# The last gate of a graph network: each tile's steps moved ahead of the next tile's sum, and its output stored by another queue

## The chip, the cores and the metric

The kernel runs on one core of one Trainium2 chip. The metric is the device time of one execution in microseconds (us), here the median of a few runs. The engines are PE (TensorE, matmuls), DVE (VectorE), ACT (ScalarE), POOL (GpSimd) and SP (SyncE, which only issues transfers). They run side by side and wait for each other through semaphores.

## The reference

There are 1250 nodes with 512 features and 21250 edges. Two mean-aggregating layers come first, and then a message layer that ends in a gated update of the nodes. The change touches only that update, and of it only the z gate and what follows:

```python
gi = agg @ W_ih.T + b_ih                  # agg: summed messages, 1250x512
gh = h @ W_hh.T + b_hh                    # h: the layer's normalized input
r = sigmoid(i_r + h_r)
z = sigmoid(i_z + h_z)                    # i_z, h_z: the z parts of gi, gh
n = tanh(i_n + r * h_n)
h_new = (1 - z) * n + z * h               # = n + z * (h - n)
bn = gamma * (h_new - run_mean) * rsqrt(run_var + 1e-5) + beta
return x + (h + bn)                       # x: the layer's input before normalizing
```

## The kernel before

The nodes are cut into ten tiles of 128 (NT = 10, the last has 98 nodes). The kernel has one straight program for each engine, and the order of its instructions is the order in which they are written; nothing reorders them. The last three stages go gate by gate, r, n and z, each over all ten tiles.

In the z stage, PE makes for every tile 24 matmuls of 128x512 into a PSUM bank (two banks, used in turn): 12 of the aggregated messages with W_ih (`z_input`) and 12 of h with W_hh, and then counts `z_done`. `z_input(n)` waits until the bank's earlier tile has been read (`z_sum`). The tiles 0 and 1 have their `z_input` ahead of the loop.

What the other engines do with tile n, with the semaphore that each counts up:

- DVE: `tb = bank + bz_b` (`z_sum`, line 1193), the bias sum.
- ACT: `tb = sigmoid(tb)` (`z_gate`, line 708).
- SP: loads h into `te` (line 401) and x + h into `tf` (line 404) from two stashes in HBM.
- POOL: `td = te - rn` (`z_diff`, line 479, h - n) and `tf = tf + B_b` (`z_base`, line 482).
- DVE, in `z_finish(n)`: `tb = tb*td` (`z_mul`, line 1178), `tb = tb + rn` (line 1181), `tb = tb*G_b` (line 1182), `tc = tb + tf` (`z_out`, line 1186).
- SP: stores `tc` to the output (line 407; line 410 for the last tile).

`rn` holds n of all tiles, `G_b` is gamma over the root of the variance, and `B_b` is beta less the scaled mean. `tb`, `tc`, `td`, `te` and `tf` have two buffers each. DVE finishes a tile one turn late:

```python
for n in range(NT):
    dve.wait_ge(S["z_done"], n + 1)
    ...
    dve.tensor_tensor(tb[n % 2][:, :], bank[n % 2], bz_b[:, :], ALU.add).then_inc(S["z_sum"], 1)
    if n:
        z_finish(n - 1)
z_finish(NT - 1)
```

Of the kernel before, what the change touches and what calls it, by code (L numbers as in the profile page):

```python
# [5 lines left out]
P = 128  # L6
# [95 lines left out]
def build_gnn(nc, x, src, dst, edge_attr, Wl0, bl0, Wr0, Wl1, bl1, Wr1, W1, b1, W2, b2, W_ih, W_hh,  # L102
# [9 lines left out]
    with ExitStack() as ctx:  # L112
# [104 lines left out]
        def inside(at, nbytes):  # L217
# [77 lines left out]
            h2_made p_done p_made xh_made h_stored xh_stored bias_loaded bias_sqrt  # L295
            u_lo u_whole sums_made
            racc_zero passed gate again R_all RT_hi RT_lo diag_made cntb_done cntb_out agg_done agg_f agg_hi agg_lo
            r_done r_sum r_made n_done n_hn n_mul n_bias n_sum n_made z_done z_sum z_gate z_diff z_mul
            z_base z_out dve_chain pool_chain gate_bias n_bias_loaded""".split()
        S = {n: ctx.enter_context(nc.semaphore("s_" + n)) for n in names}  # L300
        of_edges = "keys_made ea_T ea_hi ea_lo q_done m_in m_hi m_lo apart_made hot_made summed R_out R_T R_added".split()
# [25 lines left out]
        @block.sync  # L327
        def _(sp):

            sp.wait_ge(S["idx_zero"], 2)  # L330
            for t, a in ((dst_i, dst), (src_i, src)):
                sp.dma_start(t[:, 0, :], a[0:P * P].rearrange("(t p) -> t p", p=P)).then_inc(S["idx_loaded"], 16)
                sp.dma_start(t[0:FULL - P, 1, :], a[P * P:FULL * P].rearrange("(t p) -> t p", p=P))\
                  .then_inc(S["idx_loaded"], 16)

            sp.dma_start(dst_i[FULL - P:FULL - P + 1, 1, P - TAIL:P], dst[FULL * P:E].unsqueeze(0))\
              .then_inc(S["idx_loaded"], 16)
            sp.dma_start(src_i[FULL - P:FULL - P + 1, 1, :], src[E - P:E].unsqueeze(0)).then_inc(S["idx_loaded"], 16)
            sp.dma_start(real_i[0:FULL - P, :], dst[P * P:FULL * P].rearrange("(t p) -> t p", p=P))\
              .then_inc(S["idx_loaded"], 16)  # L340
            sp.dma_start(real_i[FULL - P:FULL - P + 1, :], dst[E - P:E].unsqueeze(0)).then_inc(S["idx_loaded"], 16)

            def stage_weights(w):
                if STAGED.index(w):

                    sp.wait_ge(S["tr_pe"], LAST_JOB[STAGED[STAGED.index(w) - 1]] + 1)
                rows_of = weight_rows[w]
                sp.dma_start(stage[:, :, 0:rows_of.shape[1]], rows_of.rearrange("(b p) k -> p b k", p=P))\
                  .then_inc(S["staged"], 16)

            sp.wait_ge(S["idx_loaded"], 16 * 8)
            sp.wait_ge(S["const"], 1)
            sp.dma_start(xt[:, 0:NT - 1, :], x[0:(NT - 1) * P, :].rearrange("(n p) d -> p n d", p=P))\
              .then_inc(S["x_loaded"], 16)
            sp.dma_start(xt[0:LAST, NT - 1, :], x[(NT - 1) * P:N, :]).then_inc(S["x_loaded"], 16)
            stage_weights("Wl0")
            sp.wait_ge(S["x_loaded"], 32)
            for t, a in ((bl0_b, bl0), (bl1_b, bl1), (b1_b, b1), (G_b, run_var), (B_b, beta)):
                sp.dma_start(t[:, :], a.partition_broadcast(P)).then_inc(S["bias_loaded"], 16)
            sp.dma_start(b2col[:, :], b2.rearrange("(k p) -> p k", p=P), allow_slow_non_contiguous=True)\  # L360
              .then_inc(S["bias_loaded"], 16)
            for w in STAGED[1:5]:
                stage_weights(w)
            stage_weights("W2")
            sp.wait_ge(S["x1_made"], NT)
            for t, a in ((br_b, b_ih[0:D]), (bz_b, b_ih[D:2 * D]), (za[0], b_hh[0:D]), (za[1], b_hh[D:2 * D])):
                sp.dma_start(t[:, :], a.partition_broadcast(P)).then_inc(S["gate_bias"], 16)
            stage_weights("hh_r")
            for n in range(NT):
                sp.wait_ge(S["xh_made"], n + 1)  # L370
                sp.dma_start(xh_stash[:, n, :], xt[:, n, :]).then_inc(S["xh_stored"], 16)

            with sp.Fori(0, passes(sp)) as w:
                sp.wait_ge(S["again"], w + 1)
                sp.sem_inc(S["gate"], 1)
                for q in range(NQUAD):
                    if q >= EB:
                        sp.wait_ge(S["ea_T"], q - EB + 1)
                    j = min(4, FULL - 4 * q)
                    e = 4 * q * P  # L380
                    sp.dma_start(ea[q % EB][:, 0:j, :], edge_attr[e:e + j * P, :].rearrange("(j p) k -> p j k", p=P))\
                      .then_inc(ea_loaded[q % EB], 16)
                    if q == NQUAD - 1:
                        sp.dma_start(ea[q % EB][:, j, :], edge_attr[E - P:E, :]).then_inc(ea_loaded[q % EB], 16)
                sp.sem_inc(S["passed"], 1)
            stage_weights("ih_r")

            sp.wait_ge(S["RT_lo"], 6)
            for t, a in ((bin_b, b_ih[2 * D:3 * D]), (bhn_b, b_hh[2 * D:3 * D]),
                         (td[0], gamma), (td[1], run_mean)):  # L390
                sp.dma_start(t[:, :], a.partition_broadcast(P)).then_inc(S["n_bias_loaded"], 16)
            for w in ("ih_n", "hh_n", "ih_z", "hh_z"):
                stage_weights(w)

            for n in range(NT):
                size = P if n < NT - 1 else LAST
                if n >= 2:
                    sp.wait_ge(S["z_diff"], n - 1)
                else:
                    sp.wait_ge(S["n_made"], NT - 1 + n)  # L400
                sp.dma_start(te[n % 2][:, :], h_stash[:, n, :]).then_inc(h_loaded[n % 2], 16)
                if n >= 2:
                    sp.wait_ge(S["z_out"], n - 1)
                sp.dma_start(tf[n % 2][:, :], xh_stash[:, n, :]).then_inc(xh_loaded[n % 2], 16)
                if n >= 1:
                    sp.wait_ge(S["z_out"], n)
                    sp.dma_start(out[(n - 1) * P:n * P, :], tc[(n - 1) % 2][:, :])\
                      .then_inc(out_stored[(n - 1) % 2], 16)
            sp.wait_ge(S["z_out"], NT)
            sp.dma_start(out[(NT - 1) * P:N, :], tc[(NT - 1) % 2][0:LAST, :]).then_inc(out_stored[(NT - 1) % 2], 16)  # L410
            for j in range(2):
                sp.wait_ge(out_stored[j], 16 * (NT // 2))

# [2 lines left out]
        def _(pool):  # L416
# [55 lines left out]
                pool.tensor_tensor(ta[n % 2][:, :], ta[n % 2][:, :], bin_b[:, :], ALU.add).then_inc(S["n_bias"], 1)  # L472

            for n in range(NT):
                pool.wait_ge(S["n_made"], n + 1)
                pool.wait_ge(h_loaded[n % 2], 16 * (n // 2 + 1))
                if n >= 2:
                    pool.wait_ge(S["z_mul"], n - 1)
                pool.tensor_tensor(td[n % 2][:, :], te[n % 2][:, :], rn[:, n, :], ALU.subtract)\
                    .then_inc(S["z_diff"], 1)  # L480
                pool.wait_ge(xh_loaded[n % 2], 16 * (n // 2 + 1))
                pool.tensor_tensor(tf[n % 2][:, :], tf[n % 2][:, :], B_b[:, :], ALU.add).then_inc(S["z_base"], 1)

# [2 lines left out]
        def _(act):  # L486
# [219 lines left out]
            for n in range(NT):  # L706
                act.wait_ge(S["z_sum"], n + 1)
                act.activation(tb[n % 2][:, :], tb[n % 2][:, :], ACT.Sigmoid).then_inc(S["z_gate"], 1)


        @block.vector
        def _(dve):
            chain = [0]

            def link(ins):
                chain[0] += 1
                ins.then_inc(S["dve_chain"], 1)
                dve.wait_ge(S["dve_chain"], chain[0])
# [453 lines left out]
            lo_part("hh_z", 3)  # L1172


            def z_finish(n):
                dve.wait_ge(S["z_gate"], n + 1)
                dve.wait_ge(S["z_diff"], n + 1)
                dve.tensor_tensor(tb[n % 2][:, :], tb[n % 2][:, :], td[n % 2][:, :], ALU.mult)\
                   .then_inc(S["z_mul"], 1)
                dve.wait_ge(S["z_mul"], n + 1)  # L1180
                link(dve.tensor_tensor(tb[n % 2][:, :], tb[n % 2][:, :], rn[:, n, :], ALU.add))
                link(dve.tensor_tensor(tb[n % 2][:, :], tb[n % 2][:, :], G_b[:, :], ALU.mult))
                dve.wait_ge(S["z_base"], n + 1)
                if n >= 2:
                    dve.wait_ge(out_stored[n % 2], 16 * (n // 2))
                dve.tensor_tensor(tc[n % 2][:, :], tb[n % 2][:, :], tf[n % 2][:, :], ALU.add)\
                   .then_inc(S["z_out"], 1)

            for n in range(NT):
                dve.wait_ge(S["z_done"], n + 1)  # L1190
                if n >= 2:
                    dve.wait_ge(S["z_out"], n - 1)
                dve.tensor_tensor(tb[n % 2][:, :], bank[n % 2], bz_b[:, :], ALU.add).then_inc(S["z_sum"], 1)
                if n:
                    z_finish(n - 1)
            z_finish(NT - 1)


        @block.tensor
# [347 lines left out]
```

## Time and profile before

| | us |
|---|---|
| median of 3 runs (812.09 to 813.32) | 813.12 |
| the profiled execution, its whole time | 812.15 |
| its span, first to last instruction | 810.2 |
| first to last z bias sum in it | 752.93 to 799.17 |
| issue of its last output store | 807.49 |

The span is what the trace shows; 1.95 us of the profiled execution lie around it. In rows of a timeline the numbers are the start and the duration in us, then the engine, the line and the operation, out<-in; a bracket holds the engine's idle time just before and what ended it. A row with SPq or ACTq is the issue of a transfer by that engine.

### The profile page before, as it was taken

How to read it: one execution, taken by the hardware profiler on the slowest of the kernel's cores; microseconds unless marked ns; L12 is line 12 of the kernel's file. 1: busy time of each engine (PE TensorE's matmuls, PEld its weight loads, DVE VectorE, ACT ScalarE, POOL GpSimd, SP SyncE). 2: the span in 40 equal slices, each digit the busy share in tenths (PEclk: the TensorE clock that was granted, in tenths of full speed). 3: DMA queues.
4: the chain of work that ended last, by engine and by line, in shares of the span. 5: the costliest groups of instructions: out<-in, count | busy, mean ns of one | idle time of the engine just before them, and what ended most of it. 6: DMA issues, size and time to landing. Idle time of an engine off the chain costs nothing.

```text
span 810.2 us, 10330 instructions
## 1 busy us (share of the span) xinstructions
PE 739.6 (91%) x3461; PEld 578.4 (71%) x3461; DVE 567.1 (70%) x1053; ACT 331.5 (41%) x628; POOL 232.2 (29%) x232
## 2 busy tenths in 40 slices
PE   4467889999999998979999999999999899999994
PEld 2144446888888886867777777777778688788883
DVE  6799997565523545658999999999956442323677
ACT  8553101111220002427888888888833412112110
POOL 1000000000000002347777777777300000345254
PEclk9999999999999999999999999999999999999997
DMA  7111000100020212668888888888511010111234
GB/s 231 22 53 52 1 0 2 53 1 2 0 91 27 93 29 83 230 227 261 262 261 259 249 253 251 246 245 249 191 53 53 0 53 1 53 52 32 97 126 133
DMA packets 55926, 92.70 MB, mean 114 GB/s; under 512 B 5476, under 2 KB 27224, under 8 KB 55870
## 3 DMA queue, kind: packets, MB, share of 16 engines
q0 software_dynamic: 13360, 43.79, 17.5%
q1 hardware_dynamic: 38222, 40.38, 16.2%
q10 hardware_dynamic: 4288, 7.80, 2.7%
q8 instruction: 32, 0.52, 0.3%
q14 instruction: 24, 0.20, 0.1%
HBM read 81.53 MB, written 10.42 MB: 113 GB/s over the span
## 4 chain that ended last, share of the span: by engine, by line
PE 71%; DVE 14%; issue 11%; DMA 2%; DVEq 1%; ACT 1%; POOL 1%; SPq 0%; ACTq 0%; POOLq 0%
PE ps L1240 28%; PE ps L1378 5%; PE ps L1380 5%; PE ps L1391 5%; PE ps L1379 5%; PE ps L1392 5%; PE ps L1325 3%; PE ps L1324 3%; DVE hot_k L838 3%; PE ps L1233 3%; PE ps L1464 3%; PE ps L1367 2%; DVE hot_b L837 2%; DVE AT L851 2%; PE ps L1260 1%
## 5 line engine op out<-in xcount | busy, mean ns | idle before, releaser
L456 POOL DMA_INDIRECT gathered<-p_table,srcI x167 | 158.1, 946 | 67.6 <-issue 50.0
L443 POOL TENSOR_TENSOR xt<-x,h 128x512 f32<-128x512 f32 x10 | 13.1, 1323 | 330.9 <-ACT h L585 330.9
L1004 DVE TENSOR_TENSOR ps<-ps,gathered 128x1024 f32<-128x1024 f32 x84 | 101.9, 1213 | 1.1 <-PE ps L1380 1.1
L1012 DVE SCALAR_TENSOR_TENSOR m_lo<-ps,m_hi 128x1024 fp32r<-128x1024 f32 x84 | 100.6, 1198 | 0.0
L605 ACT ACTIVATE m_hi<-ps 128x1024 fp32r<-128x1024 f32 x84 | 85.5, 1018 | 7.1 <-DVE ps L1004 5.7
L1260 PE MATMUL ps<-hot_k,hot_b 128*128 128x320 f16 x166 | 51.3, 339 | 29.9 <-DVE hot_k L838 29.3
L1325 PE MATMUL ps<-u_lo,AT 128*128 128x512 f32 x200 | 77.8, 389 | 0.0
L1324 PE MATMUL ps<-u_hi,AT 128*128 128x512 f32 x200 | 77.8, 389 | 0.0
L1378 PE MATMUL ps<-W1b_hi,eaT_hi 128*128 128x512 f32 x167 | 73.1, 438 | 0.9 <-DVE m_lo L1012 0.7
L1391 PE MATMUL ps<-m_hi,hot 128*128 128x512 f32 x167 | 66.1, 396 | 0.8 <-DVE m_lo L1012 0.8
L1380 PE MATMUL ps<-W1b_hi,eaT_lo 128*128 128x512 f32 x167 | 66.0, 395 | 0.0
L1379 PE MATMUL ps<-W1b_lo,eaT_hi 128*128 128x512 f32 x167 | 65.9, 395 | 0.0
L1392 PE MATMUL ps<-m_lo,hot 128*128 128x512 f32 x167 | 65.8, 394 | 0.0
L1260 PEld LDWEIGHTS ps<-hot_k,hot_b 128*128 128x128 f16 x166 | 15.7, 100 | 65.3 <-DVE hot_k L838 37.0
L1240 PE MATMUL ps<-slotA_hi,hT_hi 128*128 128x512 f32 x152 | 61.0, 401 | 0.9 <-DVE hT_lo L794 0.9
L1240 PE MATMUL ps<-slotA_hi,hT_lo 128*128 128x512 f32 x152 | 59.4, 391 | 0.0
L1240 PE MATMUL ps<-slotA_lo,hT_hi 128*128 128x512 f32 x152 | 59.2, 390 | 0.0
L611 ACT ACTIVATE apart<-iota,dstR 128x128 f32<-128x128 f32 x167 | 57.8, 395 | 1.4
L470 POOL TENSOR_TENSOR ta<-ta,rn 128x512 f32<-128x512 f32 x10 | 12.9, 1294 | 142.5 <-DVE ta L1165 142.5
L838 DVE TENSOR_SCALAR hot_k<-iota,keyA 128x320 f16<-128x320 f16 x166 | 49.8, 300 | 0.0
L1240 PE MATMUL ps<-slotB_hi,hT_hi 128*128 128x512 f32 x120 | 48.2, 401 | 0.0
L1240 PE MATMUL ps<-slotB_hi,hT_lo 128*128 128x512 f32 x120 | 46.8, 390 | 0.0
(241 smaller groups left out, 1630.7 us busy)
## 6 DMA issues: line engine op xcount, KB each, us to landing
ea<-in_edge_attr SPq DMA_DIRECT2D x41, 256.0 KB, 4.4
stage<-in_L_gnn_W_hh SPq DMA_DIRECT2D x3, 1024.0 KB, 5.3
stage<-in_L_gnn_W_ih SPq DMA_DIRECT2D x3, 1024.0 KB, 5.3
gathered<-p_table,srcI POOLq DMA_INDIRECT x167, 4.2
h_stash<-h ACTq DMA_DIRECT2D x10, 256.0 KB, 4.6
p_table<-va ACTq DMA_DIRECT2D x10, 256.0 KB, 3.5
xh_stash<-xt SPq DMA_DIRECT2D x10, 256.0 KB, 8.7
te<-h_stash SPq DMA_DIRECT2D x10, 256.0 KB, 2.9
```

The source lines that it names most:

```text
L456: pool.indirect_dma_start(out=gathered[b][:, j * D:(j + 1) * D], out_offset=None, in_=p_table[:, :], in_offset=bass.IndirectOffsetOnAxis(a ...
L605: act.activation(m_hi[n % MB][:, 0:w], psQ[n % QB][:, 0:w], ACT.Relu).then_inc(S["m_hi"], 1)
L1004: dve.tensor_tensor(psQ[n % QB][:, 0:k], psQ[n % QB][:, 0:k], gathered[n % GB][:, 0:k], ALU.add)\
L1012: dve.scalar_tensor_tensor(m_lo[n % MB][:, 0:w], psQ[n % QB][:, 0:w], 0.0, m_hi[n % MB][:, 0:w].bitcast(f32), ALU.max, ALU.subtract).then_ ...
L1240: last = pe.matmul(o, lhs[a](kc), rhs[b](kc), start=start and kc == 0 and p == 0, stop=stop and kc == KC - 1 and p == 2)
L1324: pe.matmul(o, AT[:, s, n * P:(n + 1) * P].bitcast(f32r), u_hi[:, s, :], start=s == 0, stop=False)
L1325: last = pe.matmul(o, AT[:, s, n * P:(n + 1) * P].bitcast(f32r), u_lo[:, s, :], start=False, stop=s == NT - 1)
L1378: pe.matmul(o, hi[:, e], W1b_hi[:, :], start=True, stop=False)
L1379: pe.matmul(o, hi[:, e], W1b_lo[:, :], start=False, stop=False)
L1380: last = pe.matmul(o, lo[:, e], W1b_hi[:, :], start=False, stop=True)
L1391: pe.matmul(psR, h, m_hi[n % MB][:, j * D:(j + 1) * D], start=i == 0 and j == 0, stop=False)
L1392: last = pe.matmul(psR, h, m_lo[n % MB][:, j * D:(j + 1) * D], start=False, stop=i == PAIRS_OF[g] - 1 and j == tiles_of(n) - 1)
```

## The change

DVE now also computes h - n, in `z_diff`: for tile 0 ahead of the loop, and for tile n+1 behind the bias sum of tile n. It finishes tile n in the same turn, ahead of the bias sum of tile n+1. For the last tile, two pieces are computed in earlier turns: `bhn_b = rn[9]*G_b` in the turn of tile 2 (the buffer is free by then), and in the turn of tile 8, in `z_ahead`, `td = td*G_b` and `tf = tf + bhn_b`; behind the last gate only the multiplication and the addition of `tf` are left. ACT issues the output stores, SP only the loads, and POOL keeps only `tf + B_b`.

```diff
@@ SP
             for n in range(NT):
-                size = P if n < NT - 1 else LAST
...
                 sp.dma_start(tf[n % 2][:, :], xh_stash[:, n, :]).then_inc(xh_loaded[n % 2], 16)
-                if n >= 1:
-                    sp.wait_ge(S["z_out"], n)
-                    sp.dma_start(out[(n - 1) * P:n * P, :], tc[(n - 1) % 2][:, :])\
-                      .then_inc(out_stored[(n - 1) % 2], 16)
-            sp.wait_ge(S["z_out"], NT)
-            sp.dma_start(out[(NT - 1) * P:N, :], tc[(NT - 1) % 2][0:LAST, :]).then_inc(out_stored[(NT - 1) % 2], 16)
@@ POOL
             for n in range(NT):
-                pool.wait_ge(S["n_made"], n + 1)
-                pool.wait_ge(h_loaded[n % 2], 16 * (n // 2 + 1))
-                if n >= 2:
-                    pool.wait_ge(S["z_mul"], n - 1)
-                pool.tensor_tensor(td[n % 2][:, :], te[n % 2][:, :], rn[:, n, :], ALU.subtract)\
-                    .then_inc(S["z_diff"], 1)
                 pool.wait_ge(xh_loaded[n % 2], 16 * (n // 2 + 1))
                 pool.tensor_tensor(tf[n % 2][:, :], tf[n % 2][:, :], B_b[:, :], ALU.add).then_inc(S["z_base"], 1)
@@ ACT
                 act.activation(tb[n % 2][:, :], tb[n % 2][:, :], ACT.Sigmoid).then_inc(S["z_gate"], 1)
+                size = P if n < NT - 1 else LAST
+                act.wait_ge(S["z_out"], n + 1)
+                act.dma_start(out[n * P:n * P + size, :], tc[n % 2][0:size, :]).then_inc(out_stored[n % 2], 16)
@@ DVE
+            def z_diff(n):
+                dve.wait_ge(S["n_made"], n + 1)
+                dve.wait_ge(h_loaded[n % 2], 16 * (n // 2 + 1))
+                dve.tensor_tensor(td[n % 2][:, :], te[n % 2][:, :], rn[:, n, :], ALU.subtract)\
+                   .then_inc(S["z_diff"], 1)
+            def z_ahead(n):
+                dve.wait_ge(S["z_diff"], n + 1)
+                dve.tensor_tensor(td[n % 2][:, :], td[n % 2][:, :], G_b[:, :], ALU.mult).then_inc(S["z_scaled"], 1)
+                dve.wait_ge(S["z_base"], n + 1)
+                dve.wait_ge(S["z_new"], 1)
+                dve.tensor_tensor(tf[n % 2][:, :], tf[n % 2][:, :], bhn_b[:, :], ALU.add).then_inc(S["z_scaled"], 1)
+            z_diff(0)
+            for n in range(NT):
+                dve.wait_ge(S["z_done"], n + 1)
+                if n >= 2:
+                    dve.wait_ge(S["z_out"], n - 1)
+                dve.tensor_tensor(tb[n % 2][:, :], bank[n % 2], bz_b[:, :], ALU.add).then_inc(S["z_sum"], 1)
+                if n + 1 < NT:
+                    z_diff(n + 1)
                 dve.wait_ge(S["z_gate"], n + 1)
                 dve.wait_ge(S["z_diff"], n + 1)
+                if n == NT - 1:
+                    dve.wait_ge(S["z_scaled"], 2)
                 dve.tensor_tensor(tb[n % 2][:, :], tb[n % 2][:, :], td[n % 2][:, :], ALU.mult)\
                    .then_inc(S["z_mul"], 1)
                 dve.wait_ge(S["z_mul"], n + 1)
+                if n < NT - 1:
+                    link(dve.tensor_tensor(tb[n % 2][:, :], tb[n % 2][:, :], rn[:, n, :], ALU.add))
+                    link(dve.tensor_tensor(tb[n % 2][:, :], tb[n % 2][:, :], G_b[:, :], ALU.mult))
+                    dve.wait_ge(S["z_base"], n + 1)
                 if n >= 2:
                     dve.wait_ge(out_stored[n % 2], 16 * (n // 2))
                 dve.tensor_tensor(tc[n % 2][:, :], tb[n % 2][:, :], tf[n % 2][:, :], ALU.add)\
                    .then_inc(S["z_out"], 1)
+                if n == 2:
+                    dve.tensor_tensor(bhn_b[:, :], rn[:, NT - 1, :], G_b[:, :], ALU.mult).then_inc(S["z_new"], 1)
+                if n == NT - 2:
+                    z_ahead(NT - 1)
-            for n in range(NT):
-                dve.wait_ge(S["z_done"], n + 1)
...
-                if n:
-                    z_finish(n - 1)
-            z_finish(NT - 1)
```

## Rows read from the trace of the kernel before

**Rows 1.** The chain that ended last, 750 to 811 us: its shares by line.
```profile
by line: PE ps L1240 80.7%; DVE tb L1178 4.0%; DVE tc L1186 3.1%; DVE tb L1181 2.3%; DVE tb L1182 2.3%; issue 1.9%; DVE tb L1193 0.1%
749.94 49.20 PE ps L1240 x217
```

**Rows 2.** Busy us (count) of PE, PEld, DVE, ACT, POOL by stretch; clock, DMA, GB/s.
```profile
749.90:799.20 49.30, 49.23 (x218) 40.44 (x216) 35.23 (x42) 5.69 (x9) 22.67 (x16) 1.00 0.36 118
799.20:810.20 11.00, 0.00 (x0) 0.00 (x0) 8.06 (x9) 0.63 (x1) 3.35 (x3) 0.63 0.34 114
```

**Rows 3.** Timeline behind the last matmul: DVE, POOL and SP.
```profile
799.17 0.69 DVE L1193 TENSOR_TENSOR tb<-ps,bz_b 128x512 f32<-128x512 f32 x1 [0.69 <-PE ps L1240]
799.78 0.68 DVE L1178 TENSOR_TENSOR tb<-tb,td 128x512 f32<-128x512 f32 x1
...
801.81 1.26 POOL L479 TENSOR_TENSOR td<-te,rn 128x512 f32<-128x512 f32 x1 [2.19 <-issue]
801.94 1.68 DVE L1186 TENSOR_TENSOR tc<-tb,tf 128x512 f32<-128x512 f32 x1
803.54 1.74 DVE L1178 TENSOR_TENSOR tb<-tb,td 128x512 f32<-128x512 f32 x1
...
...
806.77 0.69 DVE L1186 TENSOR_TENSOR tc<-tb,tf 128x512 f32<-128x512 f32 x1
807.49 0.38 SPq L410 DMA_DIRECT2D out<-tc  x1
```

**Rows 4.** Timeline of DVE: the first tiles, and the bias sum of tile 8.
```profile
752.93 0.69 DVE L1193 TENSOR_TENSOR tb<-ps,bz_b 128x512 f32<-128x512 f32 x1 [3.33 <-PE ps L1240]
755.65 0.69 DVE L1193 TENSOR_TENSOR tb<-ps,bz_b 128x512 f32<-128x512 f32 x1 [2.03 <-PE ps L1240]
756.25 0.68 DVE L1178 TENSOR_TENSOR tb<-tb,td 128x512 f32<-128x512 f32 x1
756.97 0.69 DVE L1181 TENSOR_TENSOR tb<-tb,rn 128x512 f32<-128x512 f32 x1
757.70 0.69 DVE L1182 TENSOR_TENSOR tb<-tb,G_b 128x512 f32<-128x512 f32 x1
758.43 0.69 DVE L1186 TENSOR_TENSOR tc<-tb,tf 128x512 f32<-128x512 f32 x1
761.09 0.69 DVE L1193 TENSOR_TENSOR tb<-ps,bz_b 128x512 f32<-128x512 f32 x1 [1.97 <-PE ps L1240]
...
793.73 0.69 DVE L1193 TENSOR_TENSOR tb<-ps,bz_b 128x512 f32<-128x512 f32 x1 [1.44 <-PE ps L1240]
```

**Rows 5.** Timelines of POOL and DVE where both work.
```profile
751.87 1.29 POOL L482 TENSOR_TENSOR tf<-tf,B_b 128x512 f32<-128x512 f32 x1
762.47 1.78 POOL L479 TENSOR_TENSOR td<-te,rn 128x512 f32<-128x512 f32 x1 [9.32 <-DVE tb L1178]
763.14 1.67 DVE L1182 TENSOR_TENSOR tb<-tb,G_b 128x512 f32<-128x512 f32 x1
```

**Rows 6.** Timelines of ACT's gate and of SP's transfers, tile 1 and loads of tile 2.
```profile
756.37 0.63 ACT L708 ACTIVATE tb<-tb 128x512 f32<-128x512 f32 x1 [2.09 <-DVE tb L1193]
759.53 0.43 SPq L401 DMA_DIRECT2D te<-h_stash  x1
760.00 0.45 SPq L404 DMA_DIRECT2D tf<-xh_stash  x1
```

**Rows 7.** Transfers: issue durations by line (ns, min/median/max), and us to landing (last number).
```profile
L591 ACTq DMA_DIRECT2D p_table<-va x10: 326/334/722, 325.5 to 357.5; - x10
te<-h_stash SPq DMA_DIRECT2D x10, 256.0 KB, 2.9
tf<-xh_stash SPq DMA_DIRECT2D x10, 256.0 KB, 3.0
out<-tc SPq DMA_DIRECT2D x9, 256.0 KB, 2.0
h_stash<-h ACTq DMA_DIRECT2D x10, 256.0 KB, 4.6
```

More of the change, by code:

```diff
@@ L297, in build_gnn @@
             racc_zero passed gate again R_all RT_hi RT_lo diag_made cntb_done cntb_out agg_done agg_f agg_hi agg_lo
-            r_done r_sum r_made n_done n_hn n_mul n_bias n_sum n_made z_done z_sum z_gate z_diff z_mul
+            r_done r_sum r_made n_done n_hn n_mul n_bias n_sum n_made z_done z_sum z_gate z_diff z_mul z_new z_scaled
             z_base z_out dve_chain pool_chain gate_bias n_bias_loaded""".split()
@@ L1172, in _ @@
             lo_part("hh_z", 3)
-            def z_finish(n):
-                dve.wait_ge(S["z_gate"], n + 1)
-                dve.wait_ge(S["z_diff"], n + 1)
[L1178 to L1182, printed above, removed]
+            def z_diff(n):
[4 more added lines that the diff above has]
+            def z_ahead(n):
+                dve.wait_ge(S["z_diff"], n + 1)
+                dve.tensor_tensor(td[n % 2][:, :], td[n % 2][:, :], G_b[:, :], ALU.mult).then_inc(S["z_scaled"], 1)
                 dve.wait_ge(S["z_base"], n + 1)
[L1184 to L1187, printed above, removed]
+                dve.wait_ge(S["z_new"], 1)
+                dve.tensor_tensor(tf[n % 2][:, :], tf[n % 2][:, :], bhn_b[:, :], ALU.add).then_inc(S["z_scaled"], 1)
+            z_diff(0)
             for n in range(NT):
@@ L1193, in _ @@
                 dve.tensor_tensor(tb[n % 2][:, :], bank[n % 2], bz_b[:, :], ALU.add).then_inc(S["z_sum"], 1)
-                if n:
-                    z_finish(n - 1)
-            z_finish(NT - 1)
+                if n + 1 < NT:
+                    z_diff(n + 1)
+                dve.wait_ge(S["z_gate"], n + 1)
+                dve.wait_ge(S["z_diff"], n + 1)
+                if n == NT - 1:
+                    dve.wait_ge(S["z_scaled"], 2)
+                dve.tensor_tensor(tb[n % 2][:, :], tb[n % 2][:, :], td[n % 2][:, :], ALU.mult)\
+                   .then_inc(S["z_mul"], 1)
+                dve.wait_ge(S["z_mul"], n + 1)
+                if n < NT - 1:
[3 more added lines that the diff above has]
+                if n >= 2:
+                    dve.wait_ge(out_stored[n % 2], 16 * (n // 2))
+                dve.tensor_tensor(tc[n % 2][:, :], tb[n % 2][:, :], tf[n % 2][:, :], ALU.add)\
+                   .then_inc(S["z_out"], 1)
+                if n == 2:
+                    dve.tensor_tensor(bhn_b[:, :], rn[:, NT - 1, :], G_b[:, :], ALU.mult).then_inc(S["z_new"], 1)
+                if n == NT - 2:
+                    z_ahead(NT - 1)
         @block.tensor
```

## The prediction

> **What bounds the kernel now.** I read the chain that ended last, then busy time by stretch, then the timelines of DVE, POOL, ACT and SP over the z stage, and last the transfers.
>
> The chain shows that through the z stage only PE matters: 49.20 us of matmuls without a gap, up to 799.14 [rows 1]. In that stretch DVE is busy 35.23 of 49.30 us [rows 2]; its bias sums wait for PE and come as fast as PE makes tiles, at 761.09 for tile 2 and at 793.73 for tile 8, which is 32.64 us for six tiles, 5.44 a tile [rows 4]. Behind the last matmul the chain is DVE's alone: no PE, 0.63 us of ACT, 8.06 us of DVE [rows 2]. From the last bias sum at 799.17 to the issue of the last store at 807.49 there are 8.32 us [rows 3]. That tail can be shortened; the 49 us ahead of it can't, but they have 14 us in which DVE could do more.
>
> In the tail the reader is to see three things [rows 3]. DVE finishes tile 8 first: from 799.78 to 803.54, 3.76 us, while the gate of tile 9 has long been ready. Then come the four steps of tile 9, of which the first takes 1.74 us. And two of these steps are long because POOL works at the same time.
>
> **What the steps cost.** A free step behind a wait on the one before starts 0.72 to 0.73 us after it, and a step that waits for nothing starts 0.60 us after it: 755.65, 756.25, 756.97, 757.70, 758.43 [rows 4]. A step lasts 0.69. ACT's sigmoid starts 0.72 after the bias sum's start and takes 0.63 [rows 6]; DVE behind it I take 0.03 later, as ACT is behind DVE, so 1.38 after the bias sum's start.
>
> Where POOL works too, they take turns: POOL's step, 1.29 us by itself, takes 1.78, and the next DVE step 1.67 in place of 0.69 [rows 5]. So one POOL step costs DVE 0.98 us. The Trainium skill (SBUF — State Buffer, section SBUF: two separate sides) has it that a DVE instruction with two SBUF inputs and a GpSimd instruction that reads SBUF exclude each other for a whole instruction. By that the price could be 1.29 and not 0.98, the first rival below.
>
> **The tail after.** Behind the last bias sum: 1.38 to the multiplication, 0.72 to the addition, 0.69 for it, 0.03 to the store's issue: 2.82 us against 8.32, if the bias sum stays at 799.17. The 5.50 are made up so: finishing tile 8 leaves the tail, -3.76; two steps less, -1.46; no POOL step beside tile 9, -1.05 (803.54 to 806.77 is 3.23 [rows 3], the same three starts free 2.18 [rows 4]); and the sigmoid, which the finish of tile 8 hid, now shows, +0.77 (1.38 less 0.61). These add up to -5.50.
>
> **The price: a fuller DVE.** Each turn now has six steps and waits for its own sigmoid. Bias sum at 0, difference at 0.60, multiplication at 1.38, then 2.10, 2.83, 3.56, and the next turn may begin 0.60 later: 4.16 us. POOL's one step left in a turn adds 0.98: SP issues `tf(n)` when `tc` of tile n-2 is done, it lands 3.0 us later [rows 7], and that falls into DVE's multiplications and additions of the next turn. So a turn is 5.14, under PE's 5.44. In before, two POOL steps ran in a turn; the one that goes to DVE costs 0.60 and no longer 0.98.
>
> But DVE starts behind. The first two bias sums are ready 2.72 us apart (752.93 and 755.65 [rows 4]), as their `z_input` was done ahead, and now tile 0 is finished in between. Tile 1: 752.93 + 4.16 = 757.09, late by 1.44. Tile 2: 762.23 (ready 761.09). Tile 2 has the extra product for `bhn_b`, 0.60, so tile 3 is at 767.97 (ready 766.53). From there DVE wins 0.30 a turn: 773.11, 778.25, 783.39, 788.53 and 793.67, and at tile 8 it again waits for PE at 793.73. PE doesn't feel it: a bank is wanted one whole turn later, and the lateness never exceeds 1.5 us.
>
> The turn of tile 8 has `z_ahead`, two steps that wait for nothing late, 1.20. So the last bias sum is at 793.73 + 5.14 + 1.20 = 800.07, late by 0.90. The gain is 5.50 - 0.90 = 4.60: last store issued at 802.89, span 805.6, the execution 807.55. Its own time before, 812.15, is 0.97 under the median, so the median comes to 808.5.
>
> Between no lateness (5.50, 807.6) and the values below I take 0.90, since the collision with POOL recurs wherever both work.
>
> **What I cost at nothing.** `te(9)`: `tc` of tile 6 is done at 783.39 + 3.56 + 0.98 + 0.69 = 788.62, SP then issues `tf(8)` and, 0.45 later, this load at 789.1; with 2.9 us to land [rows 7] it is there at 792.0, while its difference starts at 793.73 + 0.60 = 794.33. Without that cover each us late would be a us on the last bias sum. `tf(9)`: `tc` of tile 7 is done at 788.53 + 5.23 = 793.76, the load has landed at 796.8, and POOL, with 1.78 at most, is done by 798.6; `z_ahead` adds it at 793.73 + 5.14 + 0.60 = 799.47, with 0.9 to spare. SP's issues (0.43 and 0.45 [rows 6]) have no stores between them any more. The differences of tiles 0 and 1 lie in DVE's idle time, 3.33 us ahead of tile 0's bias sum [rows 4]. The wait on `z_new` is six turns old.
>
> ACT's store waits for `z_out`, and behind it on ACT stands the next sigmoid. The next bias sum ends 0.60 after `z_out` at the earliest; the issue takes 0.33 on ACT, at most 0.72 [rows 7]. With 0.72 every late turn would be 0.15 longer (0.03 + 0.72 - 0.60), eight turns 1.2: gain 3.4. The last landing: SP's stores take 2.0, ACT's to the stash 4.6 beside much other traffic [rows 7]. Between 0 and +2.6 I take 0, the nearest being a store of the same tile in the same quiet stretch.
>
> **The rivals.**
>
> *POOL holds DVE for its whole step.* Then each turn costs 4.16 + 1.29 = 5.45 and nothing is won back: the last bias sum is at 757.09 + 8 x 5.45 + 0.60 + 1.20 = 802.49, the gain 5.50 - 3.32 = 2.2, the median 810.9. For it: POOL's free 1.29. Against: the blocked DVE step beside a POOL step that had waited was 1.67 [rows 5], not 1.98. The Trainium skill's rule named above is this mechanism. Chance 0.08.
>
> *ACT's store is dear.* A long issue ahead of the sigmoid or a slower landing: gain 2.0 to 3.4, median 809.7 to 811.1. For it: 0.72 and 4.6 were seen. Against: both were in stretches with other transfers. Chance 0.09.
>
> *DVE becomes the bound (slower).* If DVE loses two steps' worth to POOL in each turn (the price 1.96), a turn is 6.12, the last bias sum 757.09 + 8 x 6.12 + 1.80 = 807.85, the store at 810.67, 3.2 later than now: 816.3. It decides from a turn of 5.72 on: (807.49 - 2.82 - 1.80 - 757.09)/8. For it: DVE runs with 0.30 us to spare. Against: half of POOL's steps are gone. Chance 0.04. A turn of about 5.6 to 5.8 would leave the time within the bound of no change: 0.04.
>
> *The forecast* (gain 3.5 to 5.5): 0.75.
>
> **How the numbers follow.** A measurement of this kernel tells 0.2%, 1.6 us, from no change. The forecast and the first two rivals are faster: 0.92. Same 0.04, slower 0.04. The range reaches from 806.8 (the whole 5.50, and 0.8 for the runs' own spread) to 811.1, the first two rivals' end.
>
> **What would show it.** In the profile after: bias sums of tiles 1 to 8 about 5.14 us apart and hardly waiting for PE until tile 8; nine differences of DVE directly behind bias sums; in each turn one DVE step of about 1.67; the last bias sum near 800.1; from it to ACT's last store 2.8 us; span 805.6. It would be wrong if turns are over 5.44, if ACT's sigmoids start later than 0.03 us after the bias sum's end, or if `tf + bhn_b` waits for POOL.

## The result, and the profile after

The changed kernel takes 808.66 us in the median of 6 runs (805.93 to 809.71), against 813.08 for 6 runs of the kernel before (812.09 to 814.22): a ratio of 0.9949, 95% interval 0.9933 to 0.9964. That is 4.4 us less, where 4.6 were forecast, and the time forecast was 808.5. In a later set of runs on one chip the ratio was 0.9947 (0.9929 to 0.9964).

The profiled execution took 809.43, its span is 807.6, and that is 2.0 us above the span that was forecast, though the stage itself went as computed. So one measure serves for all that follows: **the stage**, from the start of the first z bias sum to the issue of the last output store. Before, it is 807.49 - 752.93 = 54.56 us [rows 3, 4].

First DVE's timeline after, in the turns of tiles 3 and 4 and behind them (columns as in the rows of before; the line numbers are those of the changed kernel: L1184 the bias sum, L1168 the difference, L1191, L1195, L1196 and L1200 the four steps, L1174 and L1177 the two steps ahead):

```profile
754.85 0.69 DVE L1184 TENSOR_TENSOR tb<-ps,bz_b 128x512 f32<-128x512 f32 x1 [2.71 <-PE ps L1249]
...
769.28 0.68 DVE L1184 TENSOR_TENSOR tb<-ps,bz_b 128x512 f32<-128x512 f32 x1
769.88 0.68 DVE L1168 TENSOR_TENSOR td<-te,rn 128x512 f32<-128x512 f32 x1
770.65 0.69 DVE L1191 TENSOR_TENSOR tb<-tb,td 128x512 f32<-128x512 f32 x1
771.38 0.69 DVE L1195 TENSOR_TENSOR tb<-tb,rn 128x512 f32<-128x512 f32 x1
772.11 0.69 DVE L1196 TENSOR_TENSOR tb<-tb,G_b 128x512 f32<-128x512 f32 x1
772.83 1.67 DVE L1200 TENSOR_TENSOR tc<-tb,tf 128x512 f32<-128x512 f32 x1
774.42 0.68 DVE L1184 TENSOR_TENSOR tb<-ps,bz_b 128x512 f32<-128x512 f32 x1
...
779.33 0.69 DVE L1184 TENSOR_TENSOR tb<-ps,bz_b 128x512 f32<-128x512 f32 x1 [0.66 <-PE ps L1249]
...
795.65 0.69 DVE L1184 TENSOR_TENSOR tb<-ps,bz_b 128x512 f32<-128x512 f32 x1 [0.21 <-PE ps L1249]
...
799.23 1.66 DVE L1200 TENSOR_TENSOR tc<-tb,tf 128x512 f32<-128x512 f32 x1
800.81 0.68 DVE L1174 TENSOR_TENSOR td<-td,G_b 128x512 f32<-128x512 f32 x1
801.41 0.68 DVE L1177 TENSOR_TENSOR tf<-tf,bhn_b 128x512 f32<-128x512 f32 x1
802.01 0.68 DVE L1184 TENSOR_TENSOR tb<-ps,bz_b 128x512 f32<-128x512 f32 x1
803.38 0.69 DVE L1191 TENSOR_TENSOR tb<-tb,td 128x512 f32<-128x512 f32 x1 [0.69 <-ACT tb L695]
804.11 0.69 DVE L1200 TENSOR_TENSOR tc<-tb,tf 128x512 f32<-128x512 f32 x1
```

A turn with a POOL step in it takes 774.42 - 769.28 = 5.14 us, as forecast, and shows the one long step, 1.67. The last bias sum comes 802.01 - 754.85 = 47.16 behind the first (before 46.24 [rows 3, 4]), late by 0.92 (forecast 0.90), and it waits for nobody: DVE came to it late by itself. Behind it are only two steps (before, [rows 3], eight).

The timelines of ACT, SP and POOL around the last tiles:

```profile
800.92 0.34 ACTq L698 DMA_DIRECT2D out<-tc  x1
802.72 0.63 ACT L695 ACTIVATE tb<-tb 128x512 f32<-128x512 f32 x1 [5.71 <-DVE tb L1184]
804.84 0.58 ACTq L698 DMA_DIRECT2D out<-tc  x1
...
795.47 0.32 SPq L403 DMA_DIRECT2D tf<-xh_stash  x1
...
793.59 1.31 POOL L469 TENSOR_TENSOR tf<-tf,B_b 128x512 f32<-128x512 f32 x1 [4.07 <-DMA tf<-xh_stash]
798.85 1.49 POOL L469 TENSOR_TENSOR tf<-tf,B_b 128x512 f32<-128x512 f32 x1 [3.96 <-DMA tf<-xh_stash]
```

The last store is issued at 804.84, 2.83 behind the last bias sum (forecast 2.82), and the stage is 804.84 - 754.85 = 49.99, 4.57 less than before. POOL's last step waits for a load that SP issued at 795.47 and that took 3.4 to land; it begins at 798.85 and lengthens the step of DVE at 799.23. The store's issue at 800.92 is over long before the sigmoid at 802.72. In all ten turns the sigmoid starts 0.71 to 0.73 behind the start of its bias sum (0.72 before), so the new wait on ACT holds nothing up.

Busy time by stretch, the z matmuls and what follows (columns as in [rows 2]):

```profile
752.00:801.10 49.10, 49.05 (x217) 40.29 (x215) 43.62 (x57) 5.69 (x9) 13.21 (x9) 1.00 0.44 133
801.10:807.60 6.50, 0.00 (x0) 0.00 (x0) 2.98 (x5) 0.63 (x1) 0.00 (x0) 0.78 0.21 71
```

DVE's work behind the matmuls fell from 8.06 us [rows 2] to 2.98; it now has 43.62 us of work under 49 us of matmuls.

**Where the other 2 us are.** The first z bias sum is at 754.85 and not at 752.93, though nothing that the change touches runs in the first 740 us. The busy time by stretch shows TensorE's granted clock (third number from the end) lower in two stretches. First the profiled execution of the changed kernel above, then a second one of the same kernel, whose first z bias sum is at 751.11:

```profile
360.00:380.00 20.00, 14.99 (x57) 11.61 (x57) 12.86 (x15) 10.37 (x22) 14.47 (x16) 0.74 0.82 243
632.00:636.00 4.00, 3.99 (x10) 3.13 (x11) 0.00 (x0) 0.00 (x0) 0.00 (x0) 0.50 0.00 0
```

```profile
360.00:380.00 20.00, 15.26 (x61) 11.98 (x62) 13.78 (x16) 11.18 (x24) 14.80 (x16) 0.83 0.84 249
632.00:636.00 4.00, 4.00 (x22) 3.28 (x21) 0.69 (x1) 1.33 (x2) 0.00 (x0) 1.00 0.00 0
```

Ahead of both stretches PE has waited for some us. From 632 to 636 the first execution gets 10 matmuls done, at the lower of PE's two clocks (0.50 is 1.2 GHz), and the second 22, at the full one. The profiled execution of the kernel before lies between them, with 15 matmuls at a mean of 0.64:

```profile
632.00:636.00 4.00, 4.00 (x15) 3.18 (x15) 0.35 (x1) 0.00 (x0) 0.00 (x0) 0.64 0.00 0
```

PE's timeline has the first matmul behind this wait, in the kernel before, in the first execution of the changed kernel and in the second:

```profile
631.04 0.47 PE L1240 MATMUL ps<-slotC_hi,RT_hi 128*128 128x512 f32 x1 [3.53 <-DVE RT_lo L1102]
632.01 0.77 PE L1249 MATMUL ps<-slotC_hi,RT_hi 128*128 128x512 f32 x1 [3.53 <-DVE RT_lo L1092]
630.88 0.47 PE L1249 MATMUL ps<-slotC_hi,RT_hi 128*128 128x512 f32 x1 [3.53 <-DVE RT_lo L1092]
```

From there to the first z bias sum it is 121.89, 122.84 and 120.23 us, in the order of the clocks from 632 to 636. So of the 1.92 us between the two kernels' first z bias sums 0.97 arise ahead of this point and 0.95 behind it, and neither by the change. The stage lies behind all that and is at full clock. In it the two executions of the changed kernel agree to 0.01 us (49.99 and, below, 49.98), where whole times spread over 2 to 5 us.

### The profile page after: what moved, and what is told of

It reads as the page before. It is cut to its first block, busy times and chain, and to the rows that moved or that the text cites. A ratio compares the mean times of both kernels' runs of the same rounds, so it can differ in the third digit from the quotient of the medians.

```text
span 807.6 us, 10332 instructions
## 1 busy us (share of the span) xinstructions
PE 740.9 (92%) x3461; PEld 579.1 (72%) x3461; DVE 571.0 (71%) x1064; ACT 331.4 (41%) x628; POOL 218.0 (27%) x222
## 4 chain that ended last, share of the span: by engine, by line
PE 70%; DVE 14%; issue 11%; DMA 2%; DVEq 1%; ACT 1%; POOL 1%; SPq 0%; ACTq 0%; POOLq 0%
PE ps L1249 28%; PE ps L1387 5%; PE ps L1389 5%; PE ps L1388 5%; PE ps L1400 5%; PE ps L1401 5%; PE ps L1334 3%; PE ps L1333 3%; DVE hot_k L828 3%; PE ps L1473 3%; PE ps L1242 3%; DVE hot_b L827 2%; PE ps L1376 2%; DVE AT L841 2%; PE ps L1269 1%
```

## The experiments

Each is the changed kernel with one thing undone, moved or added, except the halves, which are added to the fold ahead of them, and the last, which starts from the kernel before. "Stage" is from its one profiled execution, "ratio" from timed runs against the kernel before on the same chip. Only two ratios, with the difference back on POOL and with the stores back at their old place, have intervals clear of the changed kernel's 0.9933 to 0.9964; what tells the others apart is the stage.

**The two steps ahead, undone.** The last tile has its four steps again:

```diff
-                if n < NT - 1:
-                    link(... rn ...); link(... G_b ...); dve.wait_ge(S["z_base"], n + 1)
+                link(... rn ...); link(... G_b ...); dve.wait_ge(S["z_base"], n + 1)
-                if n == NT - 2:
-                    z_ahead(NT - 1)
```

> The z stage is measured from the start of the first z bias sum to the issue of the last output store: 54.56 us before (752.93 to 807.49), 49.99 with the change (754.85 to 804.84). This kernel is the changed one without the two steps ahead: the last tile has its four steps behind the gate again. Theory: the two steps taken from the tail are worth 1.46, but made ahead they also delay the last bias sum by 0.92, so leaving them out costs only 0.54: stage 50.5, last bias sum on time 46.2 us after the first. Rival: the two steps are worth their full 1.46, stage 51.4, as the last bias sum is late for another reason (the POOL step alone) and stays late. In time: 0.5 or 1.4 us above the changed kernel's 808.7, so 809.2 or 810.1.

Measured: last bias sum at 46.24 (on time), stage 50.53, ratio 0.9957 (0.9940 to 0.9973). DVE's timeline of its end:

```profile
797.32 1.66 DVE L1197 TENSOR_TENSOR tc<-tb,tf 128x512 f32<-128x512 f32 x1
799.19 0.69 DVE L1184 TENSOR_TENSOR tb<-ps,bz_b 128x512 f32<-128x512 f32 x1 [0.20 <-PE ps L1242]
...
802.76 0.69 DVE L1197 TENSOR_TENSOR tc<-tb,tf 128x512 f32<-128x512 f32 x1
```

The last bias sum waits for PE, 0.20, so it isn't late. The two steps less are worth 0.54 and not 1.46: what they take from the tail, they mostly give back as lateness.

**The difference, back on POOL.**

```diff
-            z_diff(0)
...
-                if n + 1 < NT:
-                    z_diff(n + 1)
@@ POOL
+                pool.wait_ge(S["n_made"], n + 1)
+                pool.wait_ge(h_loaded[n % 2], 16 * (n // 2 + 1))
+                if n >= 2:
+                    pool.wait_ge(S["z_mul"], n - 1)
+                pool.tensor_tensor(td[n % 2][:, :], te[n % 2][:, :], rn[:, n, :], ALU.subtract)\
+                    .then_inc(S["z_diff"], 1)
```

> The changed kernel with h - n back on POOL, all else as changed. By the working of the prediction a POOL step costs DVE 0.98 and a difference on DVE 0.60: a turn would be 4.16 + 2 x 0.98 = 6.12, DVE the bound, the stage 57.7, slower than before (about 816). Rival: the difference on DVE lies in the time in which DVE waits for the sigmoid anyway (bias sum at 0, multiplication at 1.38), and POOL's difference, which would run right behind its bias step, falls into the same gap: a turn stays near 5.14, the stage at 50.0 to 50.5, the time within 0.5 us of the changed kernel's. Then that part of the change is worth nothing here.

Measured: stage 53.16, last bias sum at 50.33 (late by 4.1), ratio 0.9991 (0.9978 to 1.0003). Neither number came: it lies between. DVE's timeline in the turn of tile 6:

```profile
784.20 0.68 DVE L1189 TENSOR_TENSOR tb<-ps,bz_b 128x512 f32<-128x512 f32 x1
785.58 1.65 DVE L1194 TENSOR_TENSOR tb<-tb,td 128x512 f32<-128x512 f32 x1 [0.70 <-ACT tb L701]
787.26 0.69 DVE L1198 TENSOR_TENSOR tb<-tb,rn 128x512 f32<-128x512 f32 x1
787.99 1.66 DVE L1199 TENSOR_TENSOR tb<-tb,G_b 128x512 f32<-128x512 f32 x1
789.69 1.66 DVE L1203 TENSOR_TENSOR tc<-tb,tf 128x512 f32<-128x512 f32 x1
791.27 0.68 DVE L1189 TENSOR_TENSOR tb<-ps,bz_b 128x512 f32<-128x512 f32 x1
```

Without a difference of its own DVE's multiplication still comes 1.38 behind the bias sum, since it waits for the sigmoid: on DVE the difference is free. On POOL it isn't: this turn has three long steps and takes 7.07 us, the turn before it none, 4.17. Over the stage DVE has 11 steps over 1 us, against 7 with the change. Of POOL's eight differences in the stage three fall into the sigmoid's wait and cost nothing; the other five each lengthen a step of DVE, by 0.96 to 0.98. So moving the difference to DVE brings 3.2 us of the stage, and without it the change could hardly be told from no change.

**The stores, back at their place on SP's queue.**

```diff
                 sp.dma_start(tf[n % 2][:, :], xh_stash[:, n, :]).then_inc(xh_loaded[n % 2], 16)
+                if n >= 1:
+                    sp.wait_ge(S["z_out"], n)
+                    sp.dma_start(out[(n - 1) * P:n * P, :], tc[(n - 1) % 2][:, :])...
...                                # behind the loop, the last tile's
@@ ACT: no stores
```

> The changed kernel with the output stores issued by SP at their old place, behind the loads of the next tile, all else as changed. Theory: the load of h for tile n+1 then stands behind the store of tile n-1 on SP, but the difference of tile n+1 is wanted right behind the bias sum of tile n: DVE waits in each turn until a load issued 0.4 us after the output of tile n-1 has landed (about 3 us). A turn is 6.9 to 7.9 us, DVE the bound, the stage 64 to 70 us, the time 823 to 829: slower than before. Rival: who issues a store matters only by its issue time, 0.34 us, off the path: stage within 0.5 of 49.99.

Measured: stage 72.28, turns of 7.6 to 9.1 behind the first (4.17), ratio 1.0218 (1.0191 to 1.0246), median 829.86. Its timeline, SP and DVE:

```profile
764.59 0.34 SPq L406 DMA_DIRECT2D out<-tc  x1
764.97 0.44 SPq L400 DMA_DIRECT2D te<-h_stash  x1
...
764.47 0.68 DVE L1187 TENSOR_TENSOR tb<-ps,bz_b 128x512 f32<-128x512 f32 x1
767.91 0.69 DVE L1171 TENSOR_TENSOR td<-te,rn 128x512 f32<-128x512 f32 x1 [2.75 <-DMA te<-h_stash]
```

The load of h is issued at 764.97, behind the store, and the difference that needs it waits 2.75 us with all of DVE behind it. Stage, turns and time are all above what was expected: each turn from tile 1 on also has one step of 1.66 to 1.81 beside POOL, 1 us over a free one. So the store's move isn't a matter of issue time: it lets the loads go a turn earlier, and an early difference needs that.

**The stores on SP, but behind the loads.**

```diff
                 sp.dma_start(te[n % 2][:, :], h_stash[:, n, :]).then_inc(h_loaded[n % 2], 16)
+                if n >= 3:
+                    store(n - 3)      # waits for z_out, then the output of tile n-3
...                                # behind the loop, those of the last three tiles
@@ ACT: no stores
```

> The changed kernel with the stores issued by SP, but each only behind the loads that the same output sets free (the bias load of two tiles on, then the load of h after it). Theory: it is the place of the store on SP's queue that matters, not the engine: stage 49.5 to 50.1, time within 0.5 us of the changed kernel's. The store then starts 0.8 us behind the loads and not with them, so a load of x + h should land in 3.0 us and not in 3.46. Rival: ACT's own queue is what helps, and SP costs some of it: stage over 50.5.

Measured: stage 50.24 (751.96 to 802.20), ratio 0.9927 (0.9910 to 0.9943; 4 runs, which overlap with the changed kernel's interval). The loads of x + h landed in 2.7 us against 3.4. The stage is 0.25 longer than the changed kernel's and lies between what was expected (up to 50.1) and the rival (over 50.5). The 0.25 is lateness: the bias sum of tile 8 is late by 0.27 already, and from the second tile on none waits for PE. So of the 22 us that the stores cost at their old place the engine accounts for 0.25 at most, and the place on the queue for the rest.

**The next three and the changed kernel again, on one chip.**

> The changed kernel once more, beside the next three on the same chip. Stage (first z bias sum to the issue of the last store) 49.8 to 50.2, ratio to the kernel before 0.995. Its executions should spread over some 3 us, as those of the kernel before do, and the spread should lie ahead of the z stage: in the profile of before the first z bias sum is at 752.93, in that of the changed kernel at 754.85, though no instruction ahead of it is another.

Measured: stage 49.98, ratio 0.9947 (0.9929 to 0.9964), executions from 805.78 to 810.56 (4.8 us, where some 3 were expected), first bias sum at 751.11 (above).

*No POOL step in the stage:*

```diff
+                if n + 1 < NT:
+                    dve.wait_ge(xh_loaded[n % 2], 16 * (n // 2 + 1))
+                    dve.tensor_tensor(tf[n % 2][:, :], tf[n % 2][:, :], B_b[:, :], ALU.add).then_inc(S["z_base"], 1)
@@ POOL: no z steps; bhn_b as in the next kernel
```

> The changed kernel with POOL taken out of the z stage: DVE adds B_b to tf behind the difference, and for the last tile B_b goes into bhn_b, made in DVE's idle time ahead of the first z bias sum. Theory (POOL's step costs DVE 0.98 a turn, DVE's own step in the sigmoid's wait only what sticks out of it, 0.42): a turn 4.58 when DVE is behind, last bias sum late by 4.58 + 1.20 - 5.44 = 0.34, stage 46.24 + 0.34 + 2.82 = 49.4, no DVE step over 0.70. Rival (the long DVE steps have nothing to do with POOL): they stay at 1.67, and with one step more a turn is over 5.5, stage over 51.

Measured: stage 49.42, first turns 4.59, 4.58 and 4.58, the last bias sum late by 0.36, no DVE step over 0.69, ratio 0.9942 (0.9922 to 0.9962). The long steps are POOL's doing.

*B_b folded into the last tile's piece:*

```diff
             z_diff(0)
+            dve.wait_ge(S["n_made"], NT)
+            link(dve.tensor_tensor(bhn_b[:, :], rn[:, NT - 1, :], G_b[:, :], ALU.mult))
+            dve.tensor_tensor(bhn_b[:, :], bhn_b[:, :], B_b[:, :], ALU.add).then_inc(S["z_new"], 1)
@@ POOL
-            for n in range(NT):
+            for n in range(NT - 1):
@@ DVE
-                if n == 2:
-                    dve.tensor_tensor(bhn_b[:, :], rn[:, NT - 1, :], G_b[:, :], ALU.mult).then_inc(S["z_new"], 1)
```

> The changed kernel with POOL's step for the last tile alone taken out: B_b is added into bhn_b, made ahead of the first z bias sum. Theory: the last bias sum is late by 0.92 because the turn of tile 8 has both POOL's step (0.98) and the two steps ahead (1.20); without POOL's step it takes 4.16 + 1.20 = 5.36, under PE's 5.44, and nothing is late: stage 46.24 + 2.82 = 49.06, 0.9 under the changed kernel, time 0.1% under it. Rival: the two steps ahead alone make it late, stage unchanged at 50.0.

Measured: stage 49.08, last bias sum at 46.24, ratio 0.9927 (0.9908 to 0.9946). DVE's timeline:

```profile
796.34 0.69 DVE L1203 TENSOR_TENSOR tc<-tb,tf 128x512 f32<-128x512 f32 x1
...
798.20 0.69 DVE L1187 TENSOR_TENSOR tb<-ps,bz_b 128x512 f32<-128x512 f32 x1
```

With the last POOL step gone, the last of the four steps takes 0.69 and the bias sum is on time. The product for `bhn_b` has left the turn of tile 2 as well, but that doesn't reach the end: from tile 3 on the bias sums come every 5.44, as fast as PE. The 0.92 of lateness was the two steps ahead and POOL's step together, and either alone would fit under PE.

*The last tile in two halves of columns, on top of the fold:*

```diff
+            for c in halves:
+                dve.tensor_tensor(tb[b][:, c], bank[b][:, c], bz_b[:, c], ALU.add).then_inc(S["z_sum"], 1)
...
+            for i, c in enumerate(halves):
+                dve.wait_ge(S["z_gate"], NT + i)
+                dve.tensor_tensor(tb[b][:, c], tb[b][:, c], td[b][:, c], ALU.mult).then_inc(S["z_mul"], 1)
...
+            for i, c in enumerate(halves):
+                dve.wait_ge(S["z_mul"], NT + i)
+                dve.tensor_tensor(tc[b][:, c], tb[b][:, c], tf[b][:, c], ALU.add).then_inc(S["z_out"], 1)
@@ ACT: a sigmoid for each half; SP stores the first half, ACT the second
```

> The kernel with B_b folded, and the last tile's steps behind PE cut into two column halves of 256 (bias sums, sigmoids, multiplications, additions in turn; SP stores the first half, ACT the second). A DVE step of 512 columns takes 0.69 and one of 1024 1.21 in this profile, so one of 256 should take about 0.43; ACT's 0.60 and 1.02 give 0.40. Theory: the halves overlap, from the last bias sum to the second half's store 2.37 and not 2.82: stage 48.6. Rival: steps of half the size cost as much as whole ones (a fixed part of each), stage 49.1 or more, no gain over the fold alone.

Measured: stage 48.68, ratio 0.9918 (0.9896 to 0.9940), median 804.92, the lowest of all. From the last bias sum to the last store are 2.44 us (799.02 to 801.46), and the smaller store ends 0.4 earlier behind its issue: the span ends 2.34 behind it, against 2.76. This version beats both kernels in the stage; its whole time, like the fold's, can't be told from the changed kernel's by the intervals.

**The two moves without the order.** Difference on DVE and stores on ACT, but each tile finished one turn late and with four steps:

```diff
                 dve.tensor_tensor(tb[n % 2][:, :], bank[n % 2], bz_b[:, :], ALU.add).then_inc(S["z_sum"], 1)
+                if n:
+                    z_finish(n - 1)
                 if n + 1 < NT:
                     z_diff(n + 1)
...
+            z_finish(NT - 1)
```

> The two moves alone: h - n on DVE and the stores on ACT, but each tile finished one turn late as before, and the last tile with its four steps. Theory: the last bias sum is on time (46.24 behind the first), then DVE finishes tile 8 (starts at 0.61, 1.33, 2.06, 2.79) and tile 9 (3.39, 4.11, 4.84, 5.57, end 6.26): store at 6.29, and POOL's step for tile 9 collides in it once (0.98): stage 52.5 to 53.5, 1.1 to 2.0 under before's 54.56. Rival: once POOL does half of its steps and SP no stores, the late finish costs little: stage 51 or less, near the changed kernel's 50.0.

Measured: last bias sum at 46.24, last store at 807.10, stage 53.46, ratio 0.9972 (0.9956 to 0.9989). The stage is within what was expected; the rival's 51 isn't reached.

**The order without the moves.** The kernel before, with one edit:

```diff
-                if n:
-                    z_finish(n - 1)
-            z_finish(NT - 1)
+                z_finish(n)
```

> The kernel before with one edit: each tile is finished in its own turn. POOL makes the differences, SP stores, the last tile has four steps. Rival of the account so far (the order alone brings the 3.76 of tile 8's finish less the sigmoid's 0.77): stage 54.56 - 3.0 = 51.6. Theory, from the kernel with the difference back on POOL, whose stage was 53.16 and last bias sum at 50.33: POOL's two steps a turn make DVE late, here without the two steps ahead (1.20) by 50.33 - 1.20 - 46.24 = 2.9, and behind the last bias sum come 2.82 + 1.46: stage 53.4, within 52.5 to 54.5, time 0 to 2 us under before: most of the gain needs the difference on DVE.

Measured: last bias sum late by 2.14, stage 52.65, ratio 0.9971 (0.9957 to 0.9985). DVE's and POOL's timelines in the turn of tile 7:

```profile
788.64 0.68 DVE L1193 TENSOR_TENSOR tb<-ps,bz_b 128x512 f32<-128x512 f32 x1
790.02 1.65 DVE L1178 TENSOR_TENSOR tb<-tb,td 128x512 f32<-128x512 f32 x1 [0.70 <-ACT tb L708]
791.71 0.69 DVE L1181 TENSOR_TENSOR tb<-tb,rn 128x512 f32<-128x512 f32 x1
792.43 1.67 DVE L1182 TENSOR_TENSOR tb<-tb,G_b 128x512 f32<-128x512 f32 x1
794.13 1.66 DVE L1186 TENSOR_TENSOR tc<-tb,tf 128x512 f32<-128x512 f32 x1
...
788.08 1.80 POOL L479 TENSOR_TENSOR td<-te,rn 128x512 f32<-128x512 f32 x1 [4.07 <-issue]
789.84 1.28 POOL L482 TENSOR_TENSOR tf<-tf,B_b 128x512 f32<-128x512 f32 x1
```

The order alone brings 1.9 of the 4.6, more than the 53.4 expected would leave and well short of the rival's 3.0; the two moves alone bring 1.1. All three together, without the two steps ahead, bring 4.03 (54.56 to 50.53), a good us more than the sum.

## Why the prediction was right, point by point

- **The tail.** Forecast 2.82 from the last bias sum to the store, measured 2.83; the sigmoid that now shows is in both. Right.
- **The lateness of the last bias sum.** Forecast 0.90, measured 0.92, with the parts as worked out: one collision with POOL and two steps ahead in the turn of tile 8. The fold of B_b takes the collision away, and the lateness goes with it; leaving out the two steps does the same.
- **The turn with one POOL step.** Forecast 5.14, measured 5.14, and POOL's price 0.98 again. The rival by which POOL holds DVE for its whole 1.29 would have made the long steps 1.98; most were 1.66 or 1.67, the two longest 1.73 and 1.83. As a price it fell, but the hold itself is there. Every step of DVE that POOL lengthened in this trace and in that of the kernel before ends 0.54 to 0.56 behind the end of POOL's step, as in the longest:

```profile
782.17 1.29 POOL L469 TENSOR_TENSOR tf<-tf,B_b 128x512 f32<-128x512 f32 x1 [2.35 <-DMA tf<-xh_stash]
...
782.18 1.83 DVE L1196 TENSOR_TENSOR tb<-tb,G_b 128x512 f32<-128x512 f32 x1
```

  A free step takes 0.69, so DVE loses what is left of POOL's step when its own begins, less some 0.14: 1.14 here, where both begin together, and 0.97 at 799.23, where 1.11 are left of POOL's step from 798.85.
- **The bias sums between: missed.** The prediction had DVE late by 0.30 less each turn and waiting for PE again only at tile 8. It waited at tile 5 already (779.33 in the timeline after, 24.48 behind the first). Two of POOL's steps cost less than 0.98: the one for tile 2 ran beside a bias sum and held the difference behind it for only 0.51, and the one for tile 5 ran beside DVE's wait for PE and a bias sum. The step that failed is the loads' landing: 3.0 us was taken from before, 3.4 measured, and that moves POOL's step against DVE's. The kernel with the stores on SP behind the loads supports this: there the loads of x + h landed in 2.7, every turn from tile 1 on has its long step, the turns take 5.14 to 5.29 (5.75 with the product for `bhn_b`, 6.35 with the two steps ahead), and DVE is late to the end. In the changed kernel it made no difference to the end, as PE caught all of it up. That is luck in part: the prediction had only 0.06 us to spare at tile 8 (793.67 against 793.73), and that other kernel is 0.27 late there.
- **The difference on DVE: mis-sized.** The prediction set 0.60 for it against POOL's 0.98, though its own turn of 4.16 has no such term. It costs nothing on DVE, because the sigmoid's 1.38 covers it, and on POOL nothing in three turns of eight. The kernel with the difference back on POOL shows what the move is worth: 3.2 us for the stage.
- **The stores.** Counted as free on ACT: right. Their issues took 0.34 to 0.37, the last 0.58; no sigmoid was held up; the last landing was 2.76 behind the issue, before 2.71. So the rival of a dear store fell, and so did that of DVE as the bound, as no turn lost two whole long steps to POOL. What they are worth was not seen: at their old place they would have cost 22 us of the stage.
- **The shares of the 5.50.** As a sum of the tail's terms they hold; as values of the edits they don't, since no edit alone brings its term.
- **The median.** That it came within 0.2 us is luck in part, as the changed kernel's executions spread over 3.8 us and the profiled one was 1.9 over its own forecast. The working is to be judged by the stage: 49.96 by the prediction's times (752.93 to 802.89), 49.99 measured.

## What to carry to other kernels

When steps leave a tail for the turns before it, count the turn they go to: here it had 0.30 us to spare, and of the next 1.2 us of work 0.92 came out at the end as lateness. Put work on a busy engine first into the gaps in which it waits for another engine's answer, and take a neighbour's step that lengthens its own (here by 0.98) out of a turn that has nothing to spare. And when a step moves earlier, ask what stands ahead of its load on the queue.

## What the runs showed of the hardware

- POOL and DVE exclude each other step by step only where DVE reads two operands from SBUF. The bias sum, with one operand in PSUM, took 0.69 at 779.33 while POOL's step of 1.82 from 778.00 was still on. The Trainium skill (SBUF — State Buffer, section Who interferes with whom) has the same: a DVE instruction with at most one SBUF input, outside its 2-port modes, doesn't contend with GpSimd.
- How long a transfer takes to land depends on what starts around it and in which order. With the change a load of x + h and a store start at the same time, from SP and from ACT, and the load of h 0.36 us later. Median us to landing, columns as in [rows 7], where the same three, all from SP and some 0.4 apart with the store first, took 2.9, 3.0 and 2.0:

```profile
te<-h_stash SPq DMA_DIRECT2D x10, 256.0 KB, 3.9
tf<-xh_stash SPq DMA_DIRECT2D x10, 256.0 KB, 3.4
out<-tc ACTq DMA_DIRECT2D x9, 256.0 KB, 3.7
```

  All from SP and some 0.4 apart, but with the store last, in the kernel with the stores on SP behind the loads, they took 3.3, 2.7 and 3.4. The runs don't separate the order from the nearness in time.

- Half a step costs more than half: a DVE step on 256 columns took 0.42 us and one on 512 columns 0.69; ACT's sigmoid took 0.42 and 0.63. Two halves in a row overlap a little: DVE's pair of bias sums took 0.76.
